# Seam of preparation and states in a decoder layer: du copies shared with VectorE, first decays inside the preparation

**Profile.** How to read it: one execution, slowest core, us unless ns; L and a number is a source line. 1 busy time by engine, 2 the same in 40 slices (tenths; PEclk the granted TensorE clock), 3 DMA queues, 4 the chain that set the end, 5 groups by cost and what they waited for, 6 DMA issues and landing times.

```text
span 469.6 us, 7036 instructions; the slowest of 8 cores (462.0 to 469.6 us)
## 1 busy us (share of the span) xinstructions
PE 402.7 (86%) x2681; PEld 244.4 (52%) x2681; DVE 374.1 (80%) x463; ACT 313.5 (67%) x470; POOL 128.4 (27%) x91
## 2 busy tenths in 40 slices
PE   2999977618699999999999999999877888998975
PEld 2554323207576655665656665678523444444554
DVE  0899779999468899999999999996498887862523
ACT  0576897566998979696969696811312566677723
POOL 0001000000094166666666666630000044000000
PEclk9999999855789999999999999999975999999979
DMA  7485302024050001010101100696405946000000
GB/s 189 120 207 166 83 0 67 1 67 76 21 126 2 1 1 46 1 45 2 46 15 34 38 8 1 164 136 113 101 0 77 132 97 164 1 2 1 1 3 22
DMA packets 19584, 27.90 MB, mean 59 GB/s; under 512 B 7093, under 2 KB 14085, under 8 KB 19142
## 3 DMA queue, kind: packets, MB, share of 16 engines
q1 hardware_dynamic: 16782, 22.79, 22.3%
q0 software_dynamic: 1136, 3.58, 3.2%
q10 hardware_dynamic: 1632, 1.06, 0.8%
HBM read 23.28 MB, written 4.12 MB: 58 GB/s over the span
## 4 chain that ended last, share of the span: by engine, by line
PE 37%; DVE 19%; issue 9%; ACT 4%; POOL 2%; DMA 1%; SPq 0%; DVEq 0%; POOLq 0%; ACTq 0%
DVE weighted L1427 8%; PE tiled_ps L1158 8%; PE sum_ps L1174 6%; PE pv_ps L1276 5%; DVE half L1460 4%; DVE h L1442 4%; PE exp_ps L1245 4%; PE max_ps L1221 4%; PE out_ps L1193 3%; ACT PT L1060 1%; PE h_ps L1186 1%; PE gate_ps L1404 1%; ACT decay L1008 1%; PE v_ps L1206 1%; ACT decay L1018 1%
## 5 line engine op out<-in xcount | busy, mean ns | idle before, releaser
L1427 DVE TENSOR_TENSOR weighted<-tiled_ps,duT 128x1024 f32<-128x1024 f32 x112 | 130.2, 1211 | 12.9 <-PE tiled_ps L1158 12.8
L1158 PEld LDWEIGHTS tiled_ps<-ident,decay 128*128 128x128 f32 x896 | 99.4, 143 | 54.1 <-ACT decay L1018 36.8
L1158 PE MATMUL tiled_ps<-ident,decay 128*128 128x128 f32 x896 | 115.3, 280 | 5.2 <-ACT decay L1008 4.8
L1018 ACT ACTIVATE decay<-S,A 128x896 f32<-128x896 f32 x124 | 118.1, 1034 | 0.0
L1060 ACT ACTIVATE PT<-exp_ps 128x512 f32<-128x512 f32 (+1 forms) x104 | 55.4, 600 | 39.2 <-PE exp_ps L1245 39.0
L1460 DVE TENSOR_REDUCE half<-max_ps 128x1 f32<-128x802 f32 x64 | 60.1, 986 | 17.4 <-PE max_ps L1221 17.1
L1174 PE MATMUL sum_ps<-weighted,Bm 128*2 128x512 f32 x448 | 58.3, 592 | 6.4 <-DVE weighted L1427 6.4
L1100 POOL TENSOR_TENSOR hC<-h,C_spread 128x512 f32<-128x512 f32 x26 | 33.3, 1281 | 63.7 <-DVE h L1442 63.7
L1442 DVE TENSOR_TENSOR_SCAN h<-dA,h,dBu 128x256 f32<-128x256 f32 x64 | 48.9, 801 | 1.6 <-DVE h L1433 1.4
L1221 PE MATMUL max_ps<-Kg,Qg 99*128 99x401 bf16 x128 | 36.2, 374 | 9.6 <-DVE half L1460 5.4
L1091 POOL TENSOR_TENSOR dBu<-du_own,B_spread 128x1024 f32<-128x1024 f32 x16 | 38.3, 2396 | 0.8 <-DMA B_spread<-scratch_bcd 0.8
(11 more groups left out here) (190 smaller groups left out, 515.0 us busy)
## 6 DMA issues: line engine op xcount, KB each, us to landing
Kg<-scratch_kd SPq DMA_DIRECT2D x24, 200.1 KB
scratch_kd<-kpart SPq DMA_DIRECT2D x6, 384.0 KB, 4.9
B_spread<-scratch_bcd SPq DMA_DIRECT2D x8, 256.0 KB, 3.6
xT<-in_xT_before SPq DMA_DIRECT2D x4, 451.0 KB, 9.0
C_spread<-scratch_bcd SPq DMA_DIRECT2D x7, 256.0 KB, 3.4
mask_first<-in_mask SPq DMA_DIRECT2D x1, 1601.0 KB, 14.4
ctx<-in_ctxT SPq DMA_DIRECT2D x3, 512.0 KB, 8.6
w_in<-in_WinT SPq DMA_DIRECT2D x2, 512.0 KB, 10.1
```

Of the source, the lines that this page charges most:

```text
L1018: act.activation(E[:, q % EB, d, :], S[:, d, p * SW:(p + 1) * SW], ACT.Exp, scale=A[:, d, n:n + 1]).then_inc(s["exp_done"], 1)
L1158: mm = pe.transpose(tiled[p % TB][:, j, d * P:(d + 1) * P], E[:, (SPANS * n + b * SPANS // NB) % EB, d, at:at + P], keep["ident"][:])
L1427: dve.tensor_tensor(W[:, p % WB], tiled[p % TB][:], duT[:, 2 * i:2 * i + 2, :], ALU.mult).then_inc(s["mult_done"], 1)
```

**Old kernel.**

- time, median of 3: 472.39 us (471.66 to 473.01)
- profiled execution: its own time: 471.66 us
- its span on the slowest core: 469.6 us (cores 462.0 to 469.6)
- granted TensorE clock of the cores, mean: 0.931 to 0.943
- busy share of the span: PE, DVE, ACT, POOL: 86%, 80%, 67%, 27%
- chain that ended last: PE, DVE, issue, ACT: 37%, 19%, 9%, 4%
- granted clock 112 to 118, 118 to 124, 130 to 136, 136 to 142 us: 0.50, 0.84, 0.70, 1.00

**Task.**

```python
delta = softplus(dt_lr @ W_dt.T + dt_bias)
A = -exp(A_log)
dA = exp(einsum('bld,dn->lbdn', delta, A))
dBu = einsum('bld,bln,bld->lbdn', delta, Bp, u)
h = dA_t * h + dBu_t            # a scan over the 2048 positions
y = einsum('lbdn,bln->bld', hs, Cp) + D_skip * u
y = (y * silu(gate)) @ W_out.T
x = layernorm(x + y)            # then cross-attention and the gated cell, each with its own norm
```

**Change tried.** In `prepare`, ScalarE copies du blocks 0 to 6 only, ahead of most of the key parts, and VectorE copies blocks 7 to 13. The transposes go to banks of their own choice (`T_HOME`) and lie between the key products. ScalarE ends the preparation with the first state's decays, both spans, into the buffer at `E_AT`, and TensorE transposes pair 0 there; three tile buffers are allocated ahead of `prepare`. In `middle` the first two spans of decays and pair 0 are left out. VectorE zeroes `sum_ps` after pair 0's product and forms the core's own delta and du after pair 1's, where `prepare` formed them before; ScalarE, GpSimd and one load wait for them. The table load by `warm` goes.

```diff
+FIRST = 1
...
-        uses += [("T", c, b) for c in range(1, NCH) for b in blocks[c - 1]]
...
+        T_HOME = [(z_ps[:, b % 2, :], max(0, b - 1), 0, False) for b in range(9)]
+        T_HOME += [(ring_ps[i][:], 0, 0, True) for i in (4, 2, 3)]
+        T_HOME += [(z_ps[:, 0, :], 0, 2, False), (z_ps[:, 1, :], 0, 1, False)]
+        LATE = blocks_after[1]
...
-                def transpose_du(c):
+                def transpose_du(c, blks=None):
+
+                    pe.wait_ge(s["z_out"], 4 * NCH)
                     pe.wait_ge(s["du_done"], ENDS.index(c) + 1)
-                    for b in blocks[c - 1]:
-                        out = bank(("T", c, b))
+                    for b in blocks[c - 1] if blks is None else blks:
+                        out, early, late, keys_out = T_HOME[b]
+                        if early:
+                            pe.wait_ge(s["T_out"], early)
+                        if late:
+                            pe.wait_ge(s["T_out_late"], late)
+                        if keys_out:
+                            pe.wait_ge(s["k3_done"], len(k_units))
...
                 keys_less(4, 0)
                 keys(6)
                 z_proj(4, 1)
-                keys(7)
-                keys_less(5, 0)
-                keys_less(4, 1)
-                keys_less(6, 0)
-                keys_less(7, 0)
-                keys_less(5, 1)
-                keys_less(6, 1)
-                keys_less(7, 1)
                 pe.wait_ge(sl, 16 * 4)
                 pe.wait_ge(s["xdbc_out"], NCH)
                 for c in range(1, NCH):
...
                 pe.wait_ge(s["ones_set"], 1)
                 pe.matmul(bc_ps[0:1, ZEROS_AT:ZEROS_AT + 1], any_zero[:], ones[:], start=True, stop=True,
                           skip_group_check=True).then_inc(s["bc_done"], 1)
-                for c in range(1, NCH):
-                    transpose_du(c)
+                transpose_du(1)
+                keys(7)
+                keys_less(5, 0)
+                keys_less(4, 1)
+                transpose_du(2)
+                keys_less(6, 0)
+                keys_less(7, 0)
+                keys_less(5, 1)
+                keys_less(6, 1)
+                keys_less(7, 1)
+                transpose_du(3)
+                transpose_du(4, blocks[3][:2])
+                for p in range(FIRST):
+                    pe.wait_ge(keep["decay_done"], DB * (p + 1))
+                    for j in range(2):
+                        for d in range(DB):
+                            mm = pe.transpose(first_ps[p][:, j, d * P:(d + 1) * P],
+                                              first[:, d, (2 * p + j) * P:(2 * p + j + 1) * P], keep["ident"][:])
+                    mm.then_inc(keep["tiles_done"], 1)
+                transpose_du(4, blocks[3][2:])
...
-                        act.activation(duT[:, b, :], bank_of(("T", c, b))[:], ACT.Identity,
+                        act.activation(duT[:, b, :], T_HOME[b][0], ACT.Identity,
                                        scale=live[:, b:b + 1]).then_inc(s["T_out"], 1)
...
                 keys_part(4, 1)
+                logarithm(4)
+                duT_out(1)
+                duT_out(2)
                 keys_part(6, 0)
                 keys_part(7, 0)
                 keys_part(5, 1)
...
                 keys_part(7, 1)
                 keys_part(4, 2)
                 keys_part(5, 2)
-                logarithm(4)
+                logarithm(0)
                 keys_part(6, 2)
                 keys_part(7, 2)
-                logarithm(0)
-
-                act.activation(warm[:], live[:, 0:1], ACT.Exp).then_inc(s["table_in"], 1)
-                act.wait_ge(s["table_in"], 1)
-                for c in range(1, NCH):
-                    duT_out(c)
+
+                act.wait_ge(s["a_set"], 1)
+                act.wait_ge(s["s_done"], 2 * DB)
+                act.wait_ge(s["inproj_done"], len(in_tiles))
+                half = LP // 4
+                for lo in (0, half):
+                    for d in range(DB):
+                        act.activation(first[:, d, lo:lo + half], S[:, d, lo:lo + half], ACT.Exp,
+                                       scale=A[:, d, 0:1]).then_inc(keep["decay_done"], 1)
+                act.wait_ge(s["s_done"], PC * DB)
+                for d in range(DB):
+                    act.activation(second[:, d], S[:, d, 2 * half:4 * half], ACT.Exp,
+                                   scale=A[:, d, 0:1]).then_inc(keep["decay_done"], 1)
...
-                deltas(3)
-                sums(3)
-                deltas(4)
-                sums(4)
                 dve.wait_ge(s["a_exp"], 1)
                 dve.tensor_scalar(A[:], alog[:], -1.0, None, ALU.mult).then_inc(s["a_set"], 1)
+                deltas(3)
+                deltas(4)
+                sums(3)
+                sums(4)
                 dve.wait_ge(sl, 16 * 4)
                 dve.wait_ge(s["bc_done"], PC + 1)
                 dve.tensor_scalar(keep["flag"][:], bc_ps[0:1, ZEROS_AT:ZEROS_AT + 1], 1.0, None, ALU.min).then_inc(
...
                 dve.tensor_tensor(Bm[:], B.unsqueeze(3).broadcast_to([P, NB, NS, GWIDE]),
                                   eye[:].unsqueeze(1).broadcast_to([P, NB, NS, GWIDE]), ALU.mult).then_inc(
                     s["bm_set"], 1)
-                deltas(0)
+                dve.wait_ge(s["delta_done"], PC)
+                for b in range(LATE, NB):
+                    dve.wait_ge(s["T_done"], b + 1)
+                    dve.tensor_scalar(duT[:, b, :], T_HOME[b][0], live[:, b:b + 1], None, ALU.mult).then_inc(
+                        s["T_out_late"], 1)
...
-                for lo in (0, HALF):
-                    for d in range(DB):
-                        act.activation(E[:, 0, d, lo:lo + HALF], S[:, d, lo:lo + HALF], ACT.Exp,
-                                       scale=A[:, d, 0:1]).then_inc(s["exp_done"], 1)
                 for n in range(NS):
                     for p in range(SPANS):
                         for d in range(DB):
                             q = SPANS * n + p
-                            if q == 0:
+                            if q < 2:
...
                 pool.wait_ge(keep["dskip_loaded"], 16)
+                pool.wait_ge(s["own_delta"], 1)
                 pool.tensor_tensor(y[:], ssm["u"][:], keep["dskip"][:].unsqueeze(2).broadcast_to([P, DB, CH]),
                                    ALU.mult).then_inc(s["y_done"], 1)
+                pool.wait_ge(s["own_du"], 1)
...
-                pe.wait_ge(s["place_loaded"], 16)
                 for p in range(ALL):
-                    tiled_pair(p)
+                    if p >= FIRST:
+                        tiled_pair(p)
...
-                dve.memset(sum_ps[:], 0.0).then_inc(s["sum_zero"], 1)
...
                 for p in range(ALL):
                     weigh(p)
+                    if p == 0:
+                        dve.memset(sum_ps[:], 0.0).then_inc(s["sum_zero"], 1)
+                    if p == 1:
+                        dve.tensor_tensor(ssm["delta"][:], ssm["delta"][:], y[:], ALU.add).then_inc(s["own_delta"], 1)
+                        dve.wait_ge(s["own_delta"], 1)
+                        dve.tensor_tensor(ssm["du"][:], ssm["delta"][:], ssm["u"][:], ALU.mult).then_inc(
+                            s["own_du"], 1)
```

More of the change, by code:

```diff
@@ L81, in prepare @@
         sem = lambda n: ctx.enter_context(nc.semaphore(n))
+        first_ps, first, second = keep["tiled"], keep["decay"][:, 0], keep["decay"][:, 1]
         ring_ps = [ctx.enter_context(nc.psum_tensor(f"in_ps{i}", [P, 512], F32)) for i in range(5)]
@@ L88, in prepare @@
         XR = X2 + NX
-        w_in, w_x, w_dt = sb("w_in", [P, DK, 2 * DI]), sb("w_x", [P, DB, NX]), sb("w_dt", [XR, DI])
+        w_in, xT_own = sb("w_in", [P, DK, 2 * DI]), sb("xT_own", [P, DK, CH + HALO])
+        xT = sb("xT", [P, 2, DK, PW + HALO])
+        w_x, w_dt = sb("w_x", [P, DB, NX]), sb("w_dt", [XR, DI])
         cw, cb = sb("cw", [P, DB, TAPS]), sb("cb", [P, DB])
+        conv = [sb("conv_even", [P, DB, PW]), sb("conv_odd", [P, DB, PW])]
         alog, live, eye = sb("alog", [P, DB, NS]), sb("live", [P, NB]), sb("eye", [P, NS, GWIDE])
[L92 to L95, removed]
+        sumB = sb("sum_halves", [XR, NS])
         xdbc = sb("xdbc", [XR, CH + LP])
@@ L136, in prepare @@
                  "w_dt_zero", "x_zero", "z_done", "z_out", "exp_done", "one_plus", "lost", "less_done",
-                 "ln_done", "delta_done", "du_done", "s_done", "s_zero", "a_exp", "table_in", "bc_done", "bm_set",
+                 "ln_done", "delta_done", "du_done", "s_done", "s_zero", "a_exp", "T_out_late", "bc_done", "bm_set",
                  "T_done", "T_out", "k_done", "k1_done", "less1_done", "k2_done", "less2_done", "k3_done", "kb_step",
@@ L168, in freed @@
                 return s["gate_out"], i + 1
-            if kind == "k":
-                return s["k3_done"], i + 1
-            return s["T_out"], i + 1
+            return s["k3_done"], i + 1
         def columns(c):
@@ L791, in middle @@
```

(18 more changed lines are left out.)

**Effect.** Faster: a run takes 1.3% less time than it did.

The changed kernel takes 465.64 us (median of 4 runs, 465.10 to 467.39) against 472.64 us before: a ratio of 0.9865, 95% interval 0.9841 to 0.9889. The profiled execution took 465.45 us, its slowest core 463.7 us.

The account below looks back on a forecast made before the run. ScalarE's chain was taken to bound the seam: preparation ends 1.6 us later, yet pair 3 starts 3 us earlier, cut to 2.5 us for VectorE's zeroing and own products. Forecast 469.9 us, 80% between 467.0 and 472.9.

Parts of the forecast that it names:

- The side: Whole kernel: faster by over 0.3% with chance 0.60, within 0.3% 0.25, slower by over 0.3% 0.15.
- a states block shorter by 4.1 us: Head of states block: opens about 127.3 us, pair 3 starts at 131 instead of 134.1; 3 us won, 2.5 left.
- a preparation longer by 1.6 us: End of the preparation: ScalarE, losing seven copies but taking the decays, ends at about 127.0 us instead of 125.43.
- seven copies (4.9): ScalarE in the preparation: loses seven of fourteen du copies at 0.70 us each, 4.9 us.
- only 1.8 us of idle time: ScalarE among the key parts: early copies fill part of its 2.86 and 2.21 us store waits; 1.8 us credited.
- half-speed transposes: TensorE in the preparation: transposes at half clock, one of two reasons to credit only 1.8 us of idle time.
- a two-bank hand-over: Preparation: limits the credit; as strongest rival it stalls ScalarE, end at 131, own products on top: 474.0 us, no separate chance.
- VectorE's copies, said to be done by 125 to 126 us: End of the preparation: VectorE, relieved of two 1.2 us products, makes seven copies of about 0.6 us each by then.
- pairs 1 and 2: Head of states block: they cost 3.5 us at TensorE's low clock, so pair 3 starts at 131.
- The own products, said to take back part of 0.5 us: Head of states block: with VectorE's zeroing, 2.9 us, they hold the tile buffers' turn; 3 us won becomes 2.5.

**Why the prediction was wrong in its size.**

The prediction was 469.9 us, 2.5 us faster; measured were 465.6 us (7.0 us faster) in the first comparison and 4.6 us faster (468.14 against 472.74) in the second. From the mark on, the start of the exponential of `alog`, behind which the order of the work differs, the traces give 4.9 us in the first profile and 5.2 us in the second. The side was right. The 2.5 us were a states block shorter by 4.1 us less a preparation longer by 1.6 us: the first was about right, the second had the wrong sign, and the first comparison had some luck on top.

**The main cause.** Before, ScalarE ended the preparation with fourteen du copies and then opened the states block with 8.3 us of decays, for whose first parts TensorE and VectorE waited. With the change the decays fit into the preparation without lengthening it, because ScalarE has half of the copies taken off it and idles 2.8 us there instead of 8.2. The states block, from its opening to the last output product, falls from 197.3 to 193.0 us, and its opening, counted from the mark, from 28.7 to 28.1 us. It takes both halves: with the decays alone moved the block was 5.2 us shorter but opened 5.0 us later, and the time was that of before (ratio 0.9985, 0.9950 to 1.0020); with the decays alone left in the states block the ratio was 0.9978 (0.9940 to 1.0016); with all copies left to ScalarE 0.9976 (0.9943 to 1.0010); with the whole change 0.9865 and, timed again, 0.9890.

**The step that failed: the end of the preparation, said to come 1.6 us later; the states block opened 0.6 us earlier, and 1.3 in the second profile.** From ScalarE's end at 125.43 us I subtracted seven copies (4.9), added the decays (8.3), and credited only 1.8 us of idle time. The term that was too small is this credit. ScalarE's idle time between the mark and its end fell from 8.2 to 2.5 us, by 5.7, on the slowest cores, and by 5.4 in the medians. With 5.7 in place of 1.8 the same sum gives 125.4 - 4.9 + 8.3 - 5.7 = 123.1 us, 26.2 after that core's mark at 96.89; measured was 26.7. The half microsecond that is left is about that of the copies: I took the length of one, 0.70 us, seven times, but in sequence they overlap. Fourteen kept ScalarE busy for 8.8 us and the seven that stayed for 4.6, so 4.2 us went and not 4.9.

The rows for the idle time stood in the profile before: 5.1 us of waits for key stores and 3.1 us of waits ahead of the copies, which began 2.4 us late and then went at TensorE's pace. I reckoned with half-speed transposes and a two-bank hand-over that would eat what the new order freed. The half speed was there (granted clock 0.50 from 97 to 106 us on the slowest core), and the hand-over cost 2.5 us of waiting, but the store waits went entirely. The order of the copies is only part of this: with ScalarE's seven copies put back behind the key parts it idled 4.9 us in the median and the states block opened 1.1 to 1.9 us later. That is 2.1 of the 5.4 us. The other 3.3 us came with the rest of the new order and the fewer copies; which of these brought how much stays open.

**VectorE's copies, said to be done by 125 to 126 us (28 to 29 after the mark)**: they ended 27.6 us after the mark, and 27.1 in the second profile. One took 0.73 us where I had put 0.6 from a product of 448 columns; the seven took 4.7 us in sequence, from 118.37 to 123.05 us on the slowest core, where I had 4.2. With ScalarE faster than I thought, VectorE's copies became the last work of the preparation on most cores, and ScalarE waited 0.6 to 1.7 us at the block's opening. The Trainium skill, "VectorE: DVE Perf Modes", "Why PSUM operands drop a tier", says that fp32 operands in PSUM get no faster mode; the trace agrees, with 0.73 us for 512 columns from PSUM and 1.09 us for 1792 columns between SBUF buffers of the same operation.

**The states block, 4.1 us shorter by the forecast** (2.5 us won, with an opening 1.6 us later): measured 4.3 us, and 3.9 in the second profile, all of it by the time the first twelve pairs were summed. There TensorE's idle time went from 2.95 to 0.15 us in the first 20 us on the slowest cores, and pair 0's transposes had been done before. On the slowest core TensorE's clock was low for the first 4 us there, and pairs 1 and 2 took 3.4 us, as forecast (3.5).

**The own products, said to take back part of 0.5 us**: in the preparation they cost 1.9 to 2.6 us, since VectorE ends it. In the states block they cost 0 to 0.9 us, by core: nothing where TensorE's clock rose 5.4 us after the opening, and 0.9 us where it rose after 3 us (the first twelve pairs summed at 20.45 us with them and at 19.55 without). The median block hides this, with 193.3 us without them and 193.0 and 193.4 with them.

**The rest of the first 7.0 us.** Ahead of the mark the median core was 1.5 us earlier in the first profile of the changed kernel; from 90 to 95 us its slowest core had a granted clock of 1.00, where the slowest core before had 0.74. Timed and profiled again, the changed kernel reached the mark at 96.4 us, as the kernel before, and gained 1.1% instead of 1.35%; in five more profiles of kernels with the same work ahead of the mark, the median core reached it at 95.9 to 97.3 us. Behind the output products, where the change reorders nothing, the median core took 146.4 us before and 145.7 after. The interval of the first comparison, 5.2 to 7.5 us, leaves out the traces' 4.9 us by little, and that of the second, 3.4 to 7.0 us, takes it in. That the remainder of the first comparison is the clock outside the reordered stretch is borne out by these profiles, and not proved for the unprofiled runs.

**What to carry to other kernels.**

When work is moved to an engine ahead of a barrier, take its idle time there by what ended it, group by group, and ask of each wait whether the moved work, or work that makes room for it, can stand in it; crediting 1.8 of 8.2 us of idle time made these 8.3 us of decays look as if 1.6 us had to be paid. Moving work across a barrier pays only with room behind it on the engine that ends the stage: make the room and the move in one change, since here neither half alone gave a gain clear of the noise (ratios of 0.9985 with the decays alone moved and 0.9978 with all but them). Once one engine's tail is gone, see which engine's tail is next, and move off it what the next stage can absorb: the own products cost 1.9 to 2.6 us here and at most 0.9 there.

**What the runs showed of the hardware.**

A switch of ScalarE's function table cost 1.28 us and nothing more: the table load at 112.25 us follows the instruction that ends at 112.23, and the first decay starts at 113.54, 0.01 us after the load. Every load in the eight profiles took 1.28 us. The Trainium skill, "ScalarE: Activation LUTs", "What ACT_TABLE_LOAD costs", adds a drain of 1.38 us for 2.66 us in all; here the trace differs, and its 1.28 us count.

TensorE's clock ahead of the mark, the start of the exponential of `alog`, was not the same in equal programs: from the preceding table load to the mark it was 12.0 us on five cores of the changed kernel in one profile, with a granted clock of 0.92 to 1.00 from 85 to 95 us, and 13.7 us on all eight in the other, with 0.74 to 0.83, with the same instructions. A difference of 1.5 us between two profiles in a stretch that the change does not reorder is not to be booked as an effect of the change until a second profile shows it.
